# Mixer stage: the mask inside the difference's product, GpSimd's work held behind VectorE's weights, kept turns moved on ScalarE

**Trace summary.** One profiled execution on the slowest core, in us unless ns is written; L12 is line 12 of the kernel. 1 busy time (PEld: TensorE's weight loads), 2 busy tenths in 40 slices (PEclk: granted clock), 3 DMA queues, 4 the chain that ended last, 5 costly groups with the idle time before them and its releaser, 6 DMA issues. The chain is left out here.

```text
span 1003.8 us, 18239 instructions
## 1 busy us (share of the span) xinstructions
PE 866.1 (86%) x5344; PEld 698.6 (70%) x5344; DVE 801.5 (80%) x1296; ACT 617.4 (62%) x1058; POOL 306.8 (31%) x288
## 2 busy tenths in 40 slices
PE   4846699775986379999999999999999999999695
PEld 3744598564874157777777777877777777777484
DVE  4997922898545738999999999999999999998654
ACT  2523731443643557787778778777877877786373
POOL 2331000343664022333322233332233333222464
PEclk9978756995995689999999999999999999999798
DMA  5003540100001212222222222212222221220001
GB/s 204 1 0 74 90 58 1 63 0 1 1 0 42 54 62 72 82 75 81 69 79 82 70 82 75 84 67 76 85 69 83 74 82 68 79 72 33 1 0 42
DMA packets 71620, 58.53 MB, mean 58 GB/s; under 512 B 37344, under 2 KB 53472, under 8 KB 71456
## 3 DMA queue, kind: packets, MB, share of 16 engines
q1 hardware_dynamic: 71584, 58.08, 19.6%
HBM read 53.61 MB, written 4.46 MB: 58 GB/s over the span
## 5 line engine op out<-in xcount | busy, mean ns | idle before, releaser
L1641 DVE SCALAR_TENSOR_TENSOR arena<-ps,arena 128x511 f32<-128x511 f32 (+2 forms) x192 | 143.2, 746 | 27.6 <-ACT arena L1479 12.0
L1587 POOL TENSOR_TENSOR HL<-arena,HH 128x512 fp32r<-128x512 f32 x64 | 84.3, 1317 | 223.4 <-ACT HH L1471 181.8
L1605 POOL TENSOR_TENSOR arena<-arena 128x512 f32<-128x512 f32 x64 | 83.3, 1301 | 216.0 <-ACT arena L1520 216.0
L1660 DVE TENSOR_TENSOR arena<-arena 128x384 f32<-128x384 f32 (+2 forms) x192 | 127.3, 719 | 16.1 <-ACT arena L1515 16.1
L1404 PE MATMUL ps<-arena 128*128 128x256 f32 x512 | 127.4, 391 | 0.2 <-DVE arena L1691 0.2
L1649 DVE TENSOR_TENSOR arena<-arena 128x512 f32<-128x512 f32 x128 | 118.1, 923 | 0.0
L1485 ACT ACTIVATE arena<-ps 128x512 f32<-128x512 f32 x128 | 76.0, 594 | 66.5 <-PE ps L1369 65.0
L1349 PE MATMUL ps<-XH,HH 128*128 128x512 f32 x256 | 112.4, 439 | 3.6 <-POOL HL L1587 3.6
L425 PE MATMUL ps<-XH,ring 128*128 128x512 f32 x224 | 91.0, 406 | 17.5 <-DVE arena L519 14.2
L1404 PEld LDWEIGHTS ps<-arena 128*128 128x128 f32 x512 | 91.6, 188 | 19.7 <-issue 5.3
L1349 PE MATMUL ps<-XL,HH 128*128 128x512 f32 x256 | 100.7, 393 | 0.0
(11 more groups left out here) (218 smaller groups left out, 1893.8 us busy)
## 6 DMA issues: line engine op xcount, KB each, us to landing
arena<-in_w_zx SPq DMA_DIRECT2D x64, 256.0 KB, 3.2
arena<-cs_rows SPq DMA_DIRECT2D x64, 256.0 KB
arena<-in_w_out SPq DMA_DIRECT2D x64, 128.0 KB, 9.3
W<-in_w SPq DMA_DIRECT2D x1, 2304.0 KB, 10.3
arena<-in_w_gu SPq DMA_DIRECT2D x1, 1536.0 KB, 15.5
feature_rows<-arena SPq DMA_DIRECT2D x8, 192.0 KB, 2.6
arena<-feature_rows SPq DMA_DIRECT2D x24, 64.0 KB, 3.0
X<-in_x SPq DMA_DIRECT2D x1, 1024.0 KB, 5.7
```

The costliest lines, as they stand in the source:

```text
L1587: pool.tensor_tensor(WL[:, u % 2, :, :], WZX[:, u % 2, :, :], WH[:, u % 2, :, :].bitcast(fp32), ALU.subtract).then_inc(sem("m_wl"), 1)
L1605: pool.tensor_tensor(YA[:, back, :], YA[:, back, :], YQ[:, u % 2, :], ALU.add).then_inc(sem("m_ya"), 1)
L1641: dve.scalar_tensor_tensor(CV[:, u, s:SEQ], ps[:, BX, 0:SEQ - s], CVP[:, ds(t.tile(front, u), 1), TAPS - 1 - s:TAPS - s].squeeze(1), CV[:, ...
L1660: ins = dve.tensor_tensor(XW[:, u, lo:lo + n, :].rearrange("p c (h e) -> p c h e", h=2), blocks(XTK[:, u, 0:n * P]), D6[:, front, lo:lo + ...
```

**Old kernel.**

- time, median of 3: 1005.59 us
- the profiled execution's own time: 1005.52 us
- its span: 1003.8 us
- busy over the span: TensorE, VectorE, ScalarE, GpSimd: 86%, 80%, 62%, 31%
- busy of 550 to 650 us (inside the mixer's loop): TensorE, VectorE, ScalarE, GpSimd: 99.26, 94.40, 78.97, 31.10 us
- granted clock of TensorE in that stretch: 1.00
- weights' product of VectorE (line 1649), shortest, median and longest of 12 from 590 to 640 us: 0.68, 0.69, 1.59 us

**Task.**

```python
zxbcdt = hidden_states @ W_in
z, xbc, dt = ...
xbc = _causal_conv1d(xbc, conv_w, conv_b)        # 4 taps, then silu
dA_cs = jnp.cumsum(dA, axis=2)                    # inside each chunk
diff = dA_cs[:, :, :, None] - dA_cs[:, :, None, :]
mask = jnp.tril(jnp.ones((chunk, chunk), bool))
L = jnp.exp(jnp.where(mask[None, None, :, :, None, None], diff, -jnp.inf))
Y = jnp.einsum('bcign,bcjgn,bcijgh,bcjghp->bcighp', Cm, Bm, L, dtx)
...
yg = (Y + D * x) * _silu(z)
out = (yg * rms * norm_w) @ W_out
```

**Modification.** The mask no longer has a product of its own. The differences' product is split in two, one for each half (64 columns) of the four chunks; each half has its own DS, whose further rows hold a step matrix (ones where source row reaches the position), against rows of DM that hold -1e30 in one column each. The loads of the differences fill two copies of DS. GpSimd's low halves for A and its additions wait for VectorE's weights of tile A, and the additions and low halves for B wait for those of tile B. On ScalarE the copy of the turned tile A stands ahead of the silu of tile B.

```diff
-        DS = ring[:, 0, 0:4 * P].rearrange("p (u h j) -> p u h j", u=2, h=2)
+        DS = ring[:, :, :].rearrange("p a c -> p (a c)")[:, 0:8 * P].rearrange("p (s u h j) -> p s u h j", s=2, u=2, h=2)
...
-                sp.dma_start(DS[0:8, :, :, :].rearrange("p u h j -> p (u h j)").bitcast(fp32),
-                             csn[b, :, ds(tile, 2), :, :].rearrange("r t h j -> r (t h j)")).then_inc(sem("dm_loaded"), 16)
+                for s in range(2):
+                    sp.dma_start(DS[0:8, s, :, :, :].rearrange("p u h j -> p (u h j)").bitcast(fp32),
+                                 csn[b, :, ds(tile, 2), :, :].rearrange("r t h j -> r (t h j)")
+                                 ).then_inc(sem("dm_loaded"), 16)
...
                     if u == A and h == 0:
-                        pe.wait_ge(sem("dm_loaded"), t.value(48, 48))
+                        pe.wait_ge(sem("dm_loaded"), t.value(64, 64))
                     pe.wait_ge(sem("m_ex"), t.head(u, h - 1))
-                    pe.matmul(ps[:, BD_, :], identb[:, :], negm[:, :], start=True, stop=False)
-                    pe.matmul(ps[:, BD_, :], DS[:, u, h, :], DM[:, u, h, :], start=False,
-                              stop=True).then_inc(sem("m_d"), 1)
+                    sides = lambda v: v.rearrange("p (c s i) -> p s c i", c=CHUNKS, s=2)
+                    for s in range(2):
+                        mm = pe.matmul(sides(ps[:, BD_, :])[:, s, :, :], DS[:, s, u, h, :],
+                                       sides(DM[:, u, h, :])[:, s, :, :], start=True, stop=True)
+                    mm.then_inc(sem("m_d"), 1)
...
                     silu_x(A)
                     silu_z(A)
+                    keep_turned(A)
                     silu_x(B)
-                    keep_turned(A)
...
+            pool.affine_select(out=STEP, in_=STEP, compare_op=ALU.is_ge, fill=0.0, base=9,
+                               pattern=[[-SP, 2], [1, P]], channel_multiplier=-1)
+            halves = IND.rearrange("p (c i) -> p c i", i=SP)
+            pool.affine_select(out=halves, in_=halves, compare_op=ALU.not_equal, fill=MASKED, base=-10,
+                               pattern=[[0, 2 * CHUNKS], [-1, SP]], channel_multiplier=1)
...
+                def weighted(u):
+                    if front is not None:
+                        pool.wait_ge(sem("m_mm"), t.head(u, 1))
+
+                weighted(A)
                 if more:
                     keep_low(t, A + 2)
                 if back is not None:
                     add_squares(a_)
+                weighted(B)
+                if back is not None:
                     add_squares(b_)
                 if more:
                     keep_low(t, B + 2)
```

More of the change, by code:

```diff
@@ L135, in macaron @@
         DM = sb("DM", [P, 2, 2, SEQ], f32r)
-        negm = sb("negm", [P, HALF], bf16)
         ps = ctx.enter_context(nc.psum_tensor("ps", [P, 8, HALF], fp32))
@@ L269, in macaron @@
         IND = mp.take(SEQ)
+        STEP = mp.take(2, P)
         assert mp.at <= loads_at, (mp.at, loads_at)
@@ L1562, in mix_pool @@
         def mix_pool(pool):
-            pool.memset(DS.bitcast(fp32), 0.0)
+            pool.memset(STEP, 1.0)
             pool.memset(IND, 0.0)
@@ L1567, in mix_pool @@
             pool.wait_ge(sem("dm_step"), 1)
-            pool.memset(DS[0:10, :, :, :].bitcast(fp32), 1.0)
+            pool.affine_select(out=STEP, in_=STEP, compare_op=ALU.is_ge, fill=0.0, base=9,
[3 more added lines that the diff above has]
+                               pattern=[[0, 2 * CHUNKS], [-1, SP]], channel_multiplier=1)
+            pool.drain().then_inc(sem("dm_step"), 1)
+            pool.wait_ge(sem("dm_step"), 2)
+            pool.memset(STEP[0:10, :, :], 1.0)
             quarters = IND.rearrange("p (c i) -> p c i", i=P)
@@ L1573, in mix_pool @@
                 pool.drain().then_inc(sem("dm_step"), 1)
-                pool.wait_ge(sem("dm_step"), s + 2)
+                pool.wait_ge(sem("dm_step"), s + 3)
             pool.tensor_copy(DM.rearrange("p u h e -> p (u h) e"), IND.unsqueeze(1).broadcast_to([P, 4, SEQ]))
+            for s in range(2):
+                pool.tensor_copy(DS[:, s, :, :, :].rearrange("p u h j -> p (u h) j"),
+                                 STEP[:, s, :].unsqueeze(1).broadcast_to([P, 4, P]))
             pool.drain().then_inc(sem("dm_made"), 1)
@@ L1788, in _ @@
             pool.tensor_copy(identb[:, :], ident[:, :])
-            pool.affine_select(out=negm[:, :].rearrange("p (c i) -> p c i", i=P),
-                               in_=zerob[:, :].rearrange("p (c i) -> p c i", i=P), compare_op=ALU.is_ge, fill=MASKED,
-                               base=0, pattern=[[0, CHUNKS], [1, P]], channel_multiplier=-1)
             pool.drain().then_inc(sem("const_ready"), 1)
```

**Outcome.** The edit hardly moved the run time (-0.33%).

The kernel now takes 1003.0 us, the median of 20 runs (999.55 to 1006.37), against 1006.63 us of 20 runs of the kernel before. The ratio is 0.9967, with a 95% interval of 0.9955 to 0.9980: about 3.6 us faster, where the work taken off TensorE had been estimated at 28 us. The profiled execution took 1004.58 us, with a span of 1002.9 us.

A forecast was written before the change was run, and what follows sets the result against it. It took the two-turn ring of loads beside saturated TensorE as the bound: most of the 28 us saved becomes waiting, between 5 us gained and 8 us lost, so 1004.5 us, range 991 to 1013 us.

The forecast's parts named there:

- The saving on TensorE: Mixer's loop: four mask products of 0.23 us fewer a turn, 0.9 us of 17.0 us, 28 us over 32 turns.
- VectorE's slack: Mixer's loop: holding GpSimd's work returns VectorE's products from 1.58 to 0.69 us, leaving about 2 us of slack a turn.
- The ring of loads: GpSimd's low half, DMA queue, next difference on TensorE: two turns, 34.0 us, up to 0.3 us more per turn.
- the later start of GpSimd: GpSimd's pair starts after VectorE's last weights: 16.1 us after the turn's first difference, against 15.8 before.
- The other term: DMA queue: a fourth load for the differences adds some 0.3 us, estimated from its neighbour.
- The kept turns: ScalarE: their new place swaps two operations of 0.6 us and is worth about nothing.
- The strongest rival: Loads have more slack, ring near 16.7 us, 0.3 to 0.4 us a turn kept, 994 us; no separate chance given.

**Why the prediction was right, and where a term was off.**

**The main cause.** The change takes about 0.9 us a turn off TensorE, and in the same edit starts GpSimd's additions and low halves later, which delays, through the order of the DMA queue, two slow row broadcasts and the loads of the differences behind them. TensorE then pauses for those loads, 23.1 us between 440 and 920 us of the trace where it had paused 0.2 us: 0.86 us a turn, nearly all of what was taken off it. That leaves 3.6 us of gain (ratio 0.9967, 0.9955 to 0.9980). Shown by taking the slow transfer away: with each broadcast split in two, same bytes, the changed kernel took 980.13 us and did not pause for the loads at all, and the kernel before, with the same split, took 1005.02 us, unchanged. GpSimd's waits are not the whole of it: with both taken out of the changed kernel it took 1000.11 us, and its trace shows TensorE pausing for VectorE's products in place of the loads.

**The saving on TensorE** was put at 0.9 us a turn, 28 us in all, on the ground that a mask product costs 0.23 us and two half-width products as much as one full one. The price held: in the changed kernel the projection's last product ends at 611.62 us and the two half-width products behind it at 611.85, 0.23 us for both (the rows below). (0.9 us in 32 turns is nearer 29 us, and it would leave TensorE 16.1 us a turn, where the prediction has 16.2.) Between the two kernels with split broadcasts lie 24.9 us, which hold the whole change and not the mask alone. Waits that had hidden behind TensorE and a second load of the small matrix may have taken the 3 us that lack; no run separated them. The granted clock was 1.00, the 2.4 GHz level, in the loop before and after.

```profile
611.23 0.39 PE L1351 MATMUL ps<-XL,HH 128*128 128x512 f32 x1
...
611.45 0.40 PE L1372 MATMUL ps<-DM,ring 128*128 128x256 f32 x2
```

**VectorE's slack** was put at about 2 us a turn. It is 21.5 us in 100, 3.8 us a turn, where it had been 1.0 us (busy time went from 94.40 to 78.50 us in 100). The prediction counted the weights' products alone, and took 0.69 us for the shortest of them, which is their median (the shortest is 0.68 us). The products of 128x256 and 128x128 had been slow too: 899 and 748 ns on average, then 420 and 285. They had been slow beside GpSimd's work. In the kernel before VectorE's product took 1.58 us at 612.54 while GpSimd ran (612.24 to 613.58), and the taps, which read one operand from PSUM, took 2.31 us for three; in the changed kernel GpSimd runs beside the taps, and they take 2.32 us. The Trainium skill's page "SBUF — State Buffer", section "SBUF: two separate sides", says of the port pair that VectorE and GpSimd share that it is an exclusive lock, held for a whole instruction, and that a VectorE instruction with two operands in SBUF takes it when GpSimd's reads SBUF. The traces agree: the product at 612.54 has both operands in SBUF and ends 0.54 us after GpSimd's, and the taps have one and are as fast beside GpSimd.

The prediction took this relief as slack only, and so missed a step: without both of GpSimd's waits the changed kernel took 1000.11 us, with the wait for tile A alone 991.99 us. So the wait for tile A is worth 8 us, though the pauses for the loads fall further without it (from 12.9 to 3.5 us). That VectorE is next in line once TensorE's turn is shorter is read from the trace without the waits, where VectorE is busy 94.20 of 100 us and TensorE's output product pauses for it in 26 turns, 9.2 us in all.

**The ring of loads** (GpSimd's low half releases the weight load, the broadcasts and the loads of the differences stand behind it, and the next difference waits for those) was put at two turns and 34.0 us, up to 0.3 us more per turn after the change than before, so that most of the 28 us would be lost. In kind this is what happened. In size the increase did not come: nine loop turns took 157.31 us before and after, 17.48 us each. Of the two terms of the increase, the later start of GpSimd was 0.3 us by the prediction (16.1 against 15.8 us after the first difference) and measured 0.4 (16.19 against 15.77), but the broadcasts behind it started 0.2 us earlier than before (18.93 against 19.13 us after the first difference), since GpSimd's two operations took 2.31 us in place of 2.58 and less time passed from the weight load's issue to theirs. The prediction had not counted that. With TensorE's share of the turn 0.9 us shorter, 0.2 us earlier is still too late. The other term, 0.3 us for a fourth load, lies in the way from the broadcasts to the difference, which grew from 14.95 to between 15.1 and 15.5 us; how much of this is that load no run shows. The ring was also read from turns of 17.04 us that the program writes out; in the loop a turn took 17.48 us, and no matmul there paused for the loads before the change.

With GpSimd's wait for tile B alone removed the kernel took 991.99 us and the pauses for the loads fell from 23.1 to 12.9 us. With both waits added to the kernel before and nothing else, it took 1009.47 us, 3.8 us slower, with 12.8 us of such pauses. So the waits do put the ring later, as the prediction said.

**Why the ring is slow at all** the prediction left open; it took 15 us from the broadcasts to the difference as given. While they are under way the core moves 51 GB/s with a tenth of the DMA engines' time when each is one transfer of 2 by 64 by 512 elements, and 160 to 270 GB/s, weights included, when each is split into two of 64 by 512. The Trainium skill's page "DMA: Bandwidth & Descriptors", section "Why a DMA increments its semaphore by 16 and not by 1", says that such a transfer is given the largest number of engines up to 16 that divides the slowest dimension (of size above 1) of both sides. By that rule the first form gets 2 engines and the split form 16, and the traces agree: a tenth of 16 engines' time in the one, five to eight tenths in the other. That the small loads share those two engines is inferred, not measured by itself.

**The kept turns** (ScalarE's copy of the turned tile A, moved ahead of a silu) were called worth nothing. With split broadcasts the changed kernel took 980.13 us with the new place and 981.5 us with the old, ranges overlapping.

**The strongest rival**, more slack in the loads and 994 us, did not come true. The changed kernel without the wait for tile B is near that number (991.99 us), but it still pauses 12.9 us for the loads. The measured 1003.0 us is 1.5 us under the 1004.5 us forecast and within 991 to 1013, and the gain of 0.33% is in the class "faster by over 0.2%", which had the largest chance, 43 in 100. The range rests on the mechanism, which held. That the middle came so close is partly luck: the two terms of the ring's increase were met by a shorter stretch that it had not counted, and the turn was read from rows 0.44 us shorter than those of the loop.

**Left open:** what the second load of the small matrix costs by itself. Its issue takes the DMA queue 0.66 us for two instead of 0.28 us for one, and no kernel ran with one load and the new mask. Nor did one run with split broadcasts and without GpSimd's waits, so what the waits are worth once the loads bind nothing is open.

**What to carry to other kernels.**

When TensorE's busy time fills a loop, work taken off it is worth only what the next ring allows: follow the DMA queue's order from the first wait of the turn back to what releases its first load, and count in how many turns it closes, before you sum savings. A change that helps one engine by holding another back may delay transfers that are issued in order behind that one, so test the hold for each tile on its own; here, by taking them out one after the other, the wait for tile A was worth 8 us and the one for tile B cost 11. A broadcast of a few rows whose slowest dimension is small is worth splitting when its GB/s show a low flat line. It costs an issue, and gave 23 us here, but only after the saving on TensorE had made it the bound.

**What the runs showed of the hardware.**

While 256 KB transfers from 2 rows to 128 partitions were under way, the core moved about 51 GB/s; with each of them issued as two of 64 partitions, it moved 160 to 270 GB/s. In the changed kernel the smaller loads behind two of the slow ones let TensorE go on 15.1 us after the slow ones' issue, and 6.4 us after their own issue had ended (512.69 to 519.08 us):

```profile
503.98 1.33 SPq L1156 DMA_DIRECT2D arena<-cs_rows  x2
...
512.03 0.66 SPq L1116 DMA_DIRECT2D ring<-csj_split  x2
...
519.08 0.50 PE L1372 MATMUL ps<-DM,ring 128*128 128x256 f32 x2 [0.44 <-DMA ring<-csj_split]
```

VectorE's product of two 128x512 operands in SBUF took 0.69 us, and 1.58 us where it started while GpSimd's operation ran. Inside the program's loop a turn of the kernel before took 17.48 us and the same turn written out 17.04 us; the three taps of VectorE took 2.53 us and 2.31 us, the two broadcasts' issue 1.33 and 1.09 to 1.12 us. What in the loop costs this was not tried.
